# Three v tiles while the first weights arrive, maxima a step earlier, and a later last application

## The chip, the cores and the metric

One Trainium2 chip, eight cores, the same program on each, with its own share of the inputs; nothing is exchanged. A core has TensorE (PE, matrix products into PSUM), VectorE (DVE), ScalarE (ACT), GpSimd (POOL) and SyncE (SP), which here issues every DMA. The metric is the device time of one execution on the slowest core, in microseconds.

## The reference

64 graphs of 128 nodes with 512 features; each core takes eight. With `adj` a 0/1 matrix per graph:

```
h    = relu(layernorm(x))
edge = LN1(attn(q, k, v of h; mask = adj transposed) + h)          # layer 0, 8 heads of 64
node = LN2(attn(q2 of h; ek, ev of edge; mask = adj) + h)          # layer 1
out  = x + LN3(node + W2 gelu(W1 node + b1) + b2)                  # ffn 512 -> 2048 -> 512
```

`attn` is softmax(scores / 8, with masked entries at minus infinity) times the values; everything is float32, with biases, gains and shifts.

## The kernel before

**Tiling.** The eight graphs of a core form two groups of four (`GB`); a graph is one row block of 128 rows. A group runs through layer 0 and layer 1, and the ffn follows for both. The large products take each operand as a high and a low part (a rounded copy, and what is left), so that one product is three: high by high, high by low, low by high. A tile (128 by 512) sums four slices of the contraction, hence 12 matmuls; a half tile is 6 of them. Tiles alternate between two PSUM banks, so a tile waits until the last but one has been copied out, by ACT (q, k, q2, ek) or by DVE (v, ev).

**The opening.** SP loads four blocks of x, four quarters of w_v, then w_q, w_k and the rest. For a block of x: DVE takes its statistics (`ln_x`), POOL the norm factors, ACT applies norm and ReLU (`relu_x`, L669), PE transposes (L983), ACT copies the high part of h transposed (L679), DVE subtracts for the low part (`turn_lo`, L822). DVE makes the parts of w_v (L834, L828), ACT the high parts of the other weights (L698), DVE and POOL their low parts (L828, L606). PE runs dummy products (`warm`, L1031) before and between the transposes; then come the tiles `FIRST_TILES`: v of block 0, four of q, four of k.

**The attention layers.** A unit is one graph with four of its eight heads, so a layer of a group has eight units, and units 2b and 2b+1 belong to graph b. Per unit: PE makes scores (both units of a pair at once, L1058), DVE adds the mask and takes maxima (L889) and subtracts them (L893; together the step `shift`), ACT exponentiates (L747), PE transposes the probabilities (`pt`, L1067), ACT copies them (L736), PE multiplies with the values (`av`, L1080), DVE divides by the sum (`norm`, L901, L907), POOL adds h (`add_h`, L632). Once both units of a graph have been added, DVE takes the statistics of the row block (`ln_row`, L802), POOL makes factors (L593 to L597) and ACT applies them (`apply`, L753); ACT also recomputes h for the addition (`h_again`, L742).

**The order.** All engines follow one list that `attention_steps` and `ffn_steps` write out by hand; an engine takes those steps that concern it, in the list's order, and semaphores do the rest. Step v of a layer holds the maxima of unit v, the transpose and values of unit v - 1, and some half tiles of later projections to fill PE: `L0_HALVES` and `L1_HALVES` say how many. What is left over goes into the bridge from layer 0 to layer 1, where edge rows are transposed (`turn`, `turned`). In group 1 ACT and DVE also split pieces of w1 and w2 for the ffn (`prep_hi` L769, `prep_lo` L925), which SP loads into two buffers, each once its piece before the last has been split.

**The ffn.** 32 steps: ACT's GELU (L776, L780), DVE's split of the result (L932, L934), 12 down products on PE (L1023). The last row block of group 1, layer 1, is still normalised and applied at the start of these steps.

## Time and profile before

| | us |
|---|---|
| median of 3 runs | 406.09 (405.07 to 406.11) |
| the profiled execution | 406.05 |
| its span on the slowest core (core 6) | 404.1 |
| spans of the other cores | 402.0 to 404.0 |
| PE busy | 390.0 (97%) |
| DVE, ACT, POOL busy | 234.1 (58%), 175.4 (43%), 101.0 (25%) |
| mean granted clock of PE, by core | 0.995 to 0.999 |

A span runs from the first to the last instruction of a core; the execution's time holds some 2 us around it. Matmuls are pipelined and the profile models their ends, so a busy PE need not be one at its peak: the starts of successive matmuls tell more than the busy share. In the rows, times are microseconds from the start of the span, `x12` is a count, an arrow leads from operand to result, L with a number is the line of the kernel, and a bracket gives the idle time of the engine just before and what ended it. PEld is PE's loading of weights, which overlaps with PE; SPq is the issue of a DMA.

### The profile page before, as it was taken

How to read it: one execution, taken by the hardware profiler on the slowest of the kernel's cores; microseconds unless marked ns; L12 is line 12 of the kernel's file. 1: busy time of each engine (PE TensorE's matmuls, PEld its weight loads, DVE VectorE, ACT ScalarE, POOL GpSimd, SP SyncE). 2: the span in 40 equal slices, each digit the busy share in tenths (PEclk: the TensorE clock that was granted, in tenths of full speed). 3: DMA queues.
4: the chain of work that ended last, by engine and by line, in shares of the span. 5: the costliest groups of instructions: out<-in, count | busy, mean ns of one | idle time of the engine just before them, and what ended most of it. 6: DMA issues, size and time to landing. Idle time of an engine off the chain costs nothing. (4 is left out here: it accounts for less than half of the span.)

```text
span 404.1 us, 6060 instructions; the slowest of 8 cores (402.0 to 404.1 us)
## 1 busy us (share of the span) xinstructions
PE 390.0 (97%) x2132; PEld 327.3 (81%) x2132; DVE 234.1 (58%) x624; ACT 175.4 (43%) x312; POOL 101.0 (25%) x151
## 2 busy tenths in 40 slices
PE   8699999999999999999999999999999999999993
PEld 8478888878888888887888888788888888888882
DVE  3726777561455478965457765763892766322266
ACT  3437456735244557766735676532420111111032
POOL 3310033321022222231002322001970128900002
PEclk9999999999999999999999999999999999999997
DMA  8985001130003134261113412326300014000002
GB/s 189 317 247 185 2 27 28 28 105 0 2 26 94 63 106 107 81 188 47 54 52 93 115 57 78 105 78 131 105 0 0 28 52 114 18 0 0 2 0 104
DMA packets 18317, 30.55 MB, mean 76 GB/s; under 512 B 2032, under 2 KB 4080, under 8 KB 18288
## 3 DMA queue, kind: packets, MB, share of 16 engines
q1 hardware_dynamic: 18288, 30.18, 26.2%
q8 instruction: 17, 0.28, 0.3%
q14 instruction: 12, 0.10, 0.1%
HBM read 27.03 MB, written 3.15 MB: 75 GB/s over the span
## 5 line engine op out<-in xcount | busy, mean ns | idle before, releaser
L632 POOL TENSOR_TENSOR row<-row,h_row 128x256 f32<-128x256 f32 x32 | 23.9, 747 | 133.2 <-DVE row L907 133.2
L780 ACT ACTIVATE proj_k<-bank,bias_up 128x512 f32<-128x512 f32 x24 | 16.6, 691 | 79.6 <-PE bank L1014 79.6
L1014 PE MATMUL bank<-hT_hi,w_q_hi 128*128 128x512 f32 x96 | 39.6, 413 | 2.2 <-DVE w_q_lo L828 1.9
L1014 PE MATMUL bank<-hT_hi,w_q_lo 128*128 128x512 f32 x96 | 37.7, 392 | 0.0
L1014 PE MATMUL bank<-hT_lo,w_q_hi 128*128 128x512 f32 x96 | 37.4, 390 | 0.0
L932 DVE CAST act_hi<-proj_k 128x512 fp32r<-128x512 f32 x24 | 14.8, 617 | 36.7 <-PE bank L1023 36.1
L736 ACT ACTIVATE probT<-bank 128x512 f32<-128x512 f32 x32 | 19.1, 597 | 29.9 <-PE bank L1067 29.7
L889 DVE CUSTOM_DVE_ANT_0 prob<-bank,mask 128x128 f32<-128x128 f32 x128 | 29.4, 285 | 4.3 <-PE bank L1058 4.3
L747 ACT ACTIVATE prob<-prob 128x512 f32<-128x512 f32 x32 | 20.0, 626 | 22.9 <-DVE prob L893 22.9
L901 DVE RECIPROCAL recip<-bank 128x4 f32<-128x4 f32 x32 | 5.6, 176 | 34.6 <-PE bank L1080 34.4
L893 DVE TENSOR_TENSOR prob<-prob,peak 128x512 f32<-128x512 f32 x32 | 23.8, 745 | 1.1
L1014 PEld LDWEIGHTS bank<-hT_hi,w_q_hi 128*128 128x128 f32 x96 | 18.1, 188 | 6.5 <-issue 2.3
L934 DVE TENSOR_TENSOR act_lo<-proj_k,act_hi 128x512 fp32r<-128x512 f32 x24 | 22.5, 936 | 0.8
L1014 PEld LDWEIGHTS bank<-hT_hi,w_q_lo 128*128 128x128 f32 x96 | 18.0, 188 | 4.1
L1067 PE MATMUL bank<-ident,prob 128*128 128x128 f32 x128 | 20.1, 280 | 0.9 <-ACT prob L747 0.9
L1014 PEld LDWEIGHTS bank<-hT_lo,w_q_hi 128*128 128x128 f32 x96 | 18.1, 189 | 3.1
L1014 PE MATMUL bank<-hT_hi,w_k_hi 128*128 128x512 f32 x48 | 19.4, 404 | 0.0
L1014 PE MATMUL bank<-hT_hi,w_k_lo 128*128 128x512 f32 x48 | 18.8, 391 | 0.0
L1014 PE MATMUL bank<-hT_lo,w_k_hi 128*128 128x512 f32 x48 | 18.7, 389 | 0.0
L1080 PEld LDWEIGHTS bank<-val_v,probT 128*128 128x128 f32 x128 | 16.7, 191 | 1.3
L1080 PEld LDWEIGHTS bank<-val_ev,probT 128*128 128x128 f32 x128 | 16.7, 191 | 1.3
L1067 PEld LDWEIGHTS bank<-ident,prob 128*128 128x128 f32 x128 | 14.5, 145 | 3.6 <-ACT prob L747 1.2
(196 smaller groups left out, 1033.7 us busy)
## 6 DMA issues: line engine op xcount, KB each, us to landing
x_row<-in_ffn_w SPq DMA_DIRECT2D x32, 256.0 KB, 2.8
h_row<-in_x SPq DMA_DIRECT2D x18, 256.0 KB, 2.9
val_v<-in_x SPq DMA_DIRECT2D x8, 256.0 KB, 3.9
x_row<-in_x SPq DMA_DIRECT2D x6, 256.0 KB, 3.7
proj_q<-in_w_v SPq DMA_DIRECT2D x4, 256.0 KB, 7.4
proj_ek<-in_w_q SPq DMA_DIRECT2D x1, 1024.0 KB, 12.5
val_ev<-in_w_k SPq DMA_DIRECT2D x1, 1024.0 KB, 13.6
proj_q<-in_w_q SPq DMA_DIRECT2D x1, 1024.0 KB, 10.9
```

What stands on the lines that cost most here:

```text
L632: nc.gpsimd.tensor_tensor(dst, dst, parity_heads(h_row[b % 2][:, :], par), ALU.add).then_inc(s_add, 1)
L736: nc.scalar.activation(probT[:, :], ps_probT[:, :], ACT.Copy).then_inc(s_pt_evac, 1)
L747: nc.scalar.activation(prob[unit % 2][:, :], prob[unit % 2][:, :], ACT.Exp, scale=SCALE).then_inc(s_exp, 1)
L780: nc.scalar.activation(act_f(f), ps_tile[n % 2][:, :], ACT.Gelu, bias=bias_up[:, t:t + 1]).then_inc(s_gelu, 1)
L889: masked = nc.vector.tensor_tensor_reduce(dst[:, j, :], src[:, j, :], mask[layer][:, v // 2, :], 1.0, LOWEST, ALU.add, ALU.max, peak[:, un ...
L893: nc.vector.tensor_tensor(dst, dst, peak[:, unit % 2, :].unsqueeze(2).broadcast_to([P, HU, P]), ALU.subtract).then_inc(s_shift, 1)
L901: nc.vector.reciprocal(recip[:, par, :], src[:, :, HD]).then_inc(s_recip, 1)
L932: nc.vector.tensor_copy(hi, act_f(f)).then_inc(s_act_hi, 1)
L934: nc.vector.tensor_tensor(lo, act_f(f), hi.bitcast(F32), ALU.subtract).then_inc(s_act, 1)
L1014: last = nc.tensor.matmul(ps_tile[n % 2][:, :], lhsT, rhs, start=(k == 0 and i == 0), stop=(k == KT - 1 and i == 2))
L1067: last = nc.tensor.transpose(ps_probT[:, j * P:(j + 1) * P], prob[unit % 2][:, j * P:(j + 1) * P], ident[:, :])
L1080: last = nc.tensor.matmul(ps_av[par][:, j * HV:(j + 1) * HV], probT[:, j * P:(j + 1) * P], (val_ev if layer else val_v)[:, b, 2 * j + par, ...
```

## The change

It has four parts.

1. **Opening.** Loads go x0, x1, w_v quarter 0, x2, quarter 1, x3, quarters 2 and 3. The first tiles are v of blocks 0, 1 and 2 instead of block 0; PE does them in units of one block and one slice (three matmuls, `open_unit`) in the order of `OPEN_UNITS`, with the transposes of blocks 2 and 3 between them. The third v tile gets a bank of its own (`tile_bank`). ACT copies a transposed block ahead of the next block's ReLU; DVE takes blocks and quarters in the order of their loads; POOL makes the low part of w_v's last quarter.
2. **Maxima.** Scores of a pair are issued in the odd step before it, with the maxima of their first unit; the second unit's follow at the top of the next step. The exponential stands at the head of ACT's work of a step but for the copy of probabilities, `h_again` in the odd steps.
3. **Half tiles.** Layer 0 of group 0 has 10 of its own (8 within the steps), that of group 1 keeps 14 (11 within the steps instead of 12), and the bridge of group 1 takes two instead of one just ahead of the transpose of the last edge block.
4. **Ffn.** `apply` of the last row block moves from step 1 to step 2.

```
-LO_BY = {"pool": [(1, 2), (1, 3)]}
+LO_BY = {"pool": [(0, 3), (1, 2), (1, 3)]}
...
-FIRST_SPLITS = {1: 2, 4: 3, 6: 4, 7: 5}
-L0_TILES = (("v", 1), ("q2", 0), ("v", 2), ("q2", 1), ("v", 3), ("q2", 2), ("q2", 3))
+OPEN_V = 3
+FIRST_SPLITS = {OPEN_V: 2, OPEN_V + 3: 3, OPEN_V + 5: 4, OPEN_V + 6: 5}
+L0_TILES = ((("q2", 0), ("v", 3), ("q2", 1), ("q2", 2), ("q2", 3)),
+            (("v", 1), ("q2", 0), ("v", 2), ("q2", 1), ("v", 3), ("q2", 2), ("q2", 3)))
...
+FIRST_LOADS = (("x", 0), ("x", 1), ("w", 0), ("x", 2), ("w", 1), ("x", 3), ("w", 2), ("w", 3))
+OPEN_UNITS = ((0, 0), (0, 1), (1, 0), ("turn", 2), (1, 1), (0, 2), (1, 2), ("turn", 3), (0, 3), (1, 3),
+              ) + tuple((b, k) for b in range(2, OPEN_V) for k in range(KT))
...
-L0_HALVES = (2, 1, 2, 1, 2, 1, 2, 1)
+L0_HALVES = ((2, 0, 1, 1, 1, 1, 1, 1), (2, 1, 2, 1, 2, 1, 1, 1))
...
+        if v == 0:
+            out.append(("scores", unit))
+        if v == 0:
+            out.append(("shift", unit))
         if v % 2 == 0:
-            out.append(("scores", unit))
-        out.append(("shift", unit))
+            out.append(("shift", unit + 1))
...
             finish(unit - 1)
+        if v:
+            out.append(("exp", unit))
         if v % 2 == 0:
             if v >= 4:
                 out.append(("apply", run, v // 2 - 2))
...
-        if v % 2 == 0:
+        if v % 2 == 1:
             out.append(("h_again", run, v // 2))
+        if v == 0:
+            out.append(("exp", unit))
...
-        out.append(("exp", unit))
         if v in (3, 5, 7):
             out.append(("ln_row", run, (v - 3) // 2))
...
+        if v in (1, 3, 5):
+            out.extend([("scores", unit + 1), ("shift", unit + 1)])
-        half(L0_HALVES[v] if layer == 0 else 2 if last else L1_HALVES[v])
+        half(L0_HALVES[g][v] if layer == 0 else 2 if last else L1_HALVES[v])
...
             out.append(("apply", run, 3))
-            half(1)
+            half(2 if last else 1)
             out.append(("turn", "edge", g, 3))
...
-        if f == 1:
+        if f == 2:
             out.append(("apply", 3, 3))
...
+        def tile_bank(n):
+            return ps_av[n - 2] if 2 <= n < OPEN_V else ps_tile[n % 2]
...
-            for b in range(GB):
+            relu_x(0, 0)
+            for b in range(1, GB):
+                turn_hi("h", 0, b - 1)
                 relu_x(b, b, x_row if b < 2 else h_row)
-                if b:
-                    turn_hi("h", 0, b - 1)
             turn_hi("h", 0, GB - 1)
...
-            for b in range(GB):
-                ln_x(b, b, s_xin if b < 2 else s_xfirst, 16, x_row if b < 2 else h_row)
+            ln_x(0, 0, s_xin, 16)
+            ln_x(1, 1, s_xin, 16)
             split_first(0)
+            turn_lo("h", 0, 0)
+            ln_x(2, 2, s_xfirst, 16, h_row)
             split_first(1)
-            turn_lo("h", 0, 0)
+            turn_lo("h", 0, 1)
+            ln_x(3, 3, s_xfirst, 16, h_row)
             split_first(2)
-            turn_lo("h", 0, 1)
             turn_lo("h", 0, 2)
-            split_first(3)
             turn_lo("h", 0, 3)
...
-                    evac(TILE_NO[("v", 0, 0)])
+                    for b in range(OPEN_V):
+                        evac(TILE_NO[("v", 0, b)])
...
+            def open_unit(b, k):
+                pe.wait_ge(s_turn_lo[("h", 0)], b + 1)
+                wait_lo(pe, 0, k)
+                for i, (a, c) in enumerate(((0, 0), (0, 1), (1, 0))):
+                    last = nc.tensor.matmul(tile_bank(b)[:, :], hT[a][:, k, b * P:(b + 1) * P], (w_hi, w_lo)[c]["v"][:, k, :],
+                                            start=(k == 0 and i == 0), stop=(k == KT - 1 and i == 2))
+                if k == KT - 1:
+                    last.then_inc(s_tile, 1)
...
-            for b in range(GB):
+            for b in range(2):
                 pe.wait_ge(s_relu, b + 1)
-                turn(("h", 0), b, (x_row if b < 2 else h_row)[b % 2])
-                if b < GB - 1:
-                    warm(WARM_BETWEEN)
-            for n in range(len(FIRST_TILES)):
+                turn(("h", 0), b, x_row[b])
+                warm(WARM_BETWEEN)
+            for b, k in OPEN_UNITS:
+                if b == "turn":
+                    pe.wait_ge(s_relu, k + 1)
+                    turn(("h", 0), k, h_row[k % 2])
+                else:
+                    open_unit(b, k)
+            for n in range(OPEN_V, len(OPEN_TILES)):
                 half_tile(n, 0)
                 half_tile(n, 1)
```

## Rows read from the trace of the kernel before

**Rows 1.** The page: its head, parts 1 and 5

```profile
span 404.1 us, 6060 instructions; the slowest of 8 cores (402.0 to 404.1 us)
...
PE 390.0 (97%) x2132; PEld 327.3 (81%) x2132; DVE 234.1 (58%) x624; ACT 175.4 (43%) x312; POOL 101.0 (25%) x151
...
L1014 PE MATMUL bank<-hT_hi,w_q_lo 128*128 128x512 f32 x96 | 37.7, 392 | 0.0
```

**Rows 2.** Waits of PE: us in total, times, longest

```profile
PE bank L1014 <- DVE w_q_lo L828: 1.9, 1, 1.9
...
PE bank L1067 <- ACT prob L747: 0.9, 2, 0.5
```

**Rows 3.** Timeline of the opening: start, length, engine, line, operation

```profile
7.02 0.69 DVE L802 BATCH_NORM_STATS2 st_x<-h_row 128x6 f32<-128x512 f32 x1 [1.41 <-DMA h_row<-in_x]
...
7.59 0.81 ACT L669 ACTIVATE x_row<-x_row,ln_next 128x512 f32<-128x512 f32 x1 [0.58 <-POOL ln_next L597]
...
8.31 0.58 ACT L679 ACTIVATE hT_hi<-bank 128x512 fp32r<-128x512 f32 x1
...
9.28 1.06 PE L1031 MATMUL bank<-ident 128*128 128x128 f32 x8
...
10.49 0.99 POOL L595 TENSOR_TENSOR ln_next<-var_x,neg_half 128x1 f32<-128x1 f32 x1
...
17.02 2.19 ACT L698 ACTIVATE w_q_hi<-proj_ek 128x512 fp32r<-128x512 f32 x4 [2.49 <-DMA proj_ek<-in_w_q]
...
18.78 2.59 POOL L606 TENSOR_TENSOR w_q_lo<-proj_ek,w_q_hi 128x512 fp32r<-128x512 f32 x2 [5.98 <-ACT w_q_hi L698]
...
21.43 0.50 PE L1014 MATMUL bank<-hT_hi,w_q_hi 128*128 128x512 f32 x1 [0.27 <-POOL w_q_lo L606]
```

**Rows 4.** Timeline of PE at the first scores of group 0

```profile
41.35 1.34 PE L1058 MATMUL bank<-proj_k,proj_q 64*128 64x128 f32 x16
```

**Rows 5.** Busy time by window: PE, PEld, DVE, ACT, POOL, PEclk, DMA, GB/s

```profile
41.35:72.80 31.45, 31.45 (x230) 27.45 (x229) 24.17 (x101) 18.06 (x32) 8.55 (x18) 1.00 0.08 22
140.77:172.90 32.13, 32.13 (x237) 28.29 (x237) 27.16 (x107) 20.88 (x38) 8.92 (x17) 1.00 0.36 99
203.00:240.28 37.28, 36.34 (x246) 31.29 (x245) 25.55 (x101) 21.55 (x37) 7.40 (x15) 1.00 0.31 86
```

**Rows 6.** Timeline of PE: a lone half tile's first matmul, the next values

```profile
53.79 0.47 PE L1014 MATMUL bank<-w_v_hi,hT_hi 128*128 128x512 f32 x1
...
55.26 1.00 PE L1080 MATMUL bank<-val_v,probT 128*128 128x65 f32 x8
```

**Rows 7.** Groups by line, layer 0, group 0: busy us, mean ns, idle before

```profile
L845 DVE TENSOR_TENSOR val_v<-bank,bias_v 128x512 f32<-128x512 f32 x3 | 2.0, 678 | 1.3 <-PE bank L1014 1.3
L595 POOL TENSOR_TENSOR ln_row<-var_row,neg_half 128x1 f32<-128x1 f32 x3 | 1.7, 569 | 0.2
```

**Rows 8.** Timeline of DVE in the bridge of group 0

```profile
79.97 0.69 DVE L802 BATCH_NORM_STATS2 st_row<-row 128x6 f32<-128x512 f32 x1 [0.84 <-POOL row L632]
```

**Rows 9.** Timelines of ACT and PE in group 1, layer 1

```profile
223.16 0.63 ACT L769 ACTIVATE w_q_hi<-x_row 128x512 fp32r<-128x512 f32 x1 [2.79 <-DMA x_row<-in_ffn_w]
...
224.17 0.80 ACT L753 ACTIVATE row<-row,ln_row 128x512 f32<-128x512 f32 x1
224.87 0.80 ACT L742 ACTIVATE h_row<-h_row,ln_cur 128x512 f32<-128x512 f32 x1
225.58 0.62 ACT L747 ACTIVATE prob<-prob 128x512 f32<-128x512 f32 x1
...
226.25 0.33 PE L1067 MATMUL bank<-ident,prob 128*128 128x128 f32 x1 [0.49 <-ACT prob L747]
```

**Rows 10.** Timeline of PE in the bridge of group 1

```profile
184.23 0.55 PE L983 MATMUL bank<-ident,row 128*128 128x128 f32 x3 [0.75 <-ACT row L753]
```

**Rows 11.** Timelines of ACT and PE at the start of the ffn

```profile
250.52 0.82 ACT L753 ACTIVATE row<-row,ln_row 128x512 f32<-128x512 f32 x1 [3.85 <-POOL ln_row L597]
...
253.70 0.50 PE L1023 MATMUL bank<-w_ek_hi,act_hi 128*128 128x512 f32 x1 [0.81 <-DVE act_lo L934]
```

More of the change, by code:

```diff
@@ L133, in attention_steps @@
         if u == 0:
-            tiles(L0_TILES)
+            tiles(L0_TILES[g])
         if u == LAYER_UNITS:
@@ L244, in attention_steps @@
                 prep(2)
-            half(3)
+            half(len(halves))
     if last:
@@ L499, in _ @@
         def _(sp):
-            for b in range(GB):
-                dst, landed = (x_row, s_xin) if b < 2 else (h_row, s_xfirst)
-                sp.dma_start(dst[b % 2][:, :], x_v[0, b]).then_inc(landed[b % 2], 16)
+            first_pieces = w["v"].rearrange("(k p) n -> p k n", p=P)
+            for what, i in FIRST_LOADS:
+                if what == "x":
+                    dst, landed = (x_row, s_xin) if i < 2 else (h_row, s_xfirst)
+                    sp.dma_start(dst[i % 2][:, :], x_v[0, i]).then_inc(landed[i % 2], 16)
+                else:
+                    sp.dma_start(stage_of["v"][:, i, :], first_pieces[:, i, :]).then_inc(s_first[i], 16)
             for i, kind in enumerate(W_ORDER):
@@ L508, in _ @@
                 pieces = w[kind].rearrange("(k p) n -> p k n", p=P)
-                if i == 0:
-                    for k in range(KT):
-                        sp.dma_start(stage_of[kind][:, k, :], pieces[:, k, :]).then_inc(s_first[k], 16)
-                else:
+                if i > 0:
                     sp.dma_start(stage_of[kind], pieces).then_inc(s_stage[i % 3], 16)
@@ L711, in evac @@
                     bias = col[:, COL[kind], m:m + 1]
-                nc.scalar.activation(dst, ps_tile[n % 2][:, :], ACT.Identity, bias=bias).then_inc(s_evac[n % 2], 1)
+                nc.scalar.activation(dst, tile_bank(n)[:, :], ACT.Identity, bias=bias).then_inc(s_evac[n % 2], 1)
             def keep():
                 nc.scalar.activation(ln_cur[:, :, :], ln_next[:, :, :], ACT.Copy).then_inc(s_keep, 1)
-            for b in range(GB):
+            relu_x(0, 0)
+            for b in range(1, GB):
+                turn_hi("h", 0, b - 1)
                 relu_x(b, b, x_row if b < 2 else h_row)
-                if b:
-                    turn_hi("h", 0, b - 1)
             turn_hi("h", 0, GB - 1)
@@ L726, in _ @@
             act.wait_ge(s_const, 32)
-            for n in range(len(FIRST_TILES)):
+            for n in range(len(OPEN_TILES)):
                 evac(n)
@@ L844, in evac @@
                 dst = (val_v if kind == "v" else val_ev)[:, b, :, 0:HD]
[L845 removed]
+                nc.vector.tensor_tensor(dst, tile_bank(n)[:, :].rearrange("p (h d) -> p h d", h=H),
                                         bias_row[kind][:, :].rearrange("p (h d) -> p h d", h=H),
@@ L855, in _ @@
             nc.vector.memset(val_v[:, :, :, HD:HV], 1.0).then_inc(s_ones, 1)
-            for b in range(GB):
-                ln_x(b, b, s_xin if b < 2 else s_xfirst, 16, x_row if b < 2 else h_row)
+            ln_x(0, 0, s_xin, 16)
+            ln_x(1, 1, s_xin, 16)
             split_first(0)
+            turn_lo("h", 0, 0)
+            ln_x(2, 2, s_xfirst, 16, h_row)
             split_first(1)
-            turn_lo("h", 0, 0)
+            turn_lo("h", 0, 1)
+            ln_x(3, 3, s_xfirst, 16, h_row)
             split_first(2)
-            turn_lo("h", 0, 1)
             turn_lo("h", 0, 2)
-            split_first(3)
             turn_lo("h", 0, 3)
-            for i, k in LO_BY["dve"][KT:]:
+            for i, k in LO_BY["dve"][KT - 1:]:
                 split_lo(i, k)
@@ L1033, in _ @@
             warm(WARM_UPS)
-            for b in range(GB):
+            for b in range(2):
                 pe.wait_ge(s_relu, b + 1)
-                turn(("h", 0), b, (x_row if b < 2 else h_row)[b % 2])
-                if b < GB - 1:
-                    warm(WARM_BETWEEN)
-            for n in range(len(FIRST_TILES)):
+                turn(("h", 0), b, x_row[b])
[4 more added lines that the diff above has]
+                    turn(("h", 0), k, h_row[k % 2])
+                else:
+                    open_unit(b, k)
+            for n in range(OPEN_V, len(OPEN_TILES)):
                 half_tile(n, 0)
```

8 lines of the change are left out of this document (4 added, 4 removed).

## The prediction

> **What bounds the kernel now.** I read the page first. TensorE (PE) is busy for 97% of the span of 404.1 us, VectorE (DVE) for 58% [rows 1]. PE is the bound, so the views that matter show what PE still waits for. Its waits are few; the largest are a first q tile that waits for the low part of w_q and two transposes of probabilities that wait for an exponential [rows 2]. A bracket counts idle time from the modelled end of the matmul before, 0.39 us after its start [rows 1], while matmuls of 512 columns start 0.23 us apart: 87 of them, from 21.43 on, fill the time until the first scores at 41.35, 19.92 us [rows 3, 4], 0.229 each. So a stall of PE is 0.16 us longer than its bracket. Then I went through the timeline of the opening [rows 3], the sums of the attention layers by window [rows 5] and the neighbourhood of each stall.
>
> Two kinds of time can go: the stalls after the opening, and the opening itself, in which PE warms up on dummy products and then has one v tile (12 matmuls) to do before w_q is there; q's first tile waits 1.9 us [rows 2], and PE runs without holes from 21.43 only [rows 3]. The cores end between 402.0 and 404.1 us [rows 1]; I work on the slowest. The profiled execution took 406.05 us, 1.95 more than its span; the median is 406.09.
>
> **The change part by part.**
>
> *Two more v tiles in the opening.* 24 matmuls (v tiles 1 and 2 of group 0) leave the first layer. A half tile standing by itself costs 1.47 us of PE's time [rows 6]; step 1 loses its half tile wholly (1.47), and steps 2, 4 and 6 lose one of two, 6 x 0.229 = 1.38 each: together 5.6 us off that layer. What do they cost in the opening? PE's work is the same, so the price is how much later q's tiles run without holes.
> Loads: SP issues eight as before, in another order. The third landed at 7.0 (x's third block) [rows 3]; now the third is w_v's first quarter, and x's third and fourth blocks come one and two places later. What lies behind them in SP's queue, w_q first, does not move, since the bytes ahead are the same. The load of w_q2 waits for the low part of w_v's last quarter, about a microsecond later than now; its split on ACT stands behind q's fourth tile, some 10 us further on, which covers that (beyond it, each us late is one on k's tiles).
> ACT: the copy of a transposed block now goes ahead of the next block's ReLU. The ReLU of the second block ran at 7.59, the copy of the first at 8.31 [rows 3]; turned round, the copy runs from about 8.1 to 8.7 and the ReLU to 9.5, 1.1 us later. PE transposes the second block from 9.55 to 10.1, then runs 4 dummy products (1.06 [rows 3]): the first v matmuls start at about 11.2.
> From there: 36 matmuls x 0.229 = 8.2, and the transposes of the third and fourth block in between, about 0.45 each: 20.3 if nothing is late. Late may be two things. First, the low part of the last quarter, which POOL now makes: 1.3 us (half of 2.59 [rows 3]), behind the fourth block's norm factors. That block is loaded two places later, so I put POOL's end near 16.8, and PE's arrival there near 16.4. Second, the first q tile needs its bank, which v tile 1 held: DVE frees it only behind two low parts of w_q. ACT began to split w_q at 17.02 [rows 3], on its landing; now the last copy of h stands ahead, to about 17.9. Then 0.6 to the first high part, 1.3 for two low parts, two copies of v at 0.68 [rows 7]: about 21.2. I take 21.2 for the start of q, between 20.3 (nothing late) and 22.5 (POOL's factors and subtraction both slow). q and k need 96 x 0.229 = 22.0: first scores at 43.2 against 41.35 [rows 4], +1.85, bounds +0.95 and +3.15. Moving the tiles is worth 5.6 - 1.85 = 3.75.
>
> The trace has a POOL instruction that took 0.99 at 10.49 [rows 3] and 0.57 in the layers [rows 7]. The Trainium skill, "SBUF — State Buffer", section "Who interferes with whom", has a VectorE operation with two SBUF inputs and a reading GpSimd operation exclude each other, the later one waiting out the earlier; this speaks against giving POOL the last low part, and the stretched row agrees with it. By that rule POOL's subtraction could wait out one of DVE's, about 0.7, and the time would be 0.7 above my sum.
>
> *The first layer of group 0 with fewer tiles.* PE's 31.45 us from the first scores to the last transpose of the layer [rows 5] become 25.85. Does another engine become the limit? DVE was busy for 24.17 [rows 5]; two of three copies of v go (1.36 [rows 7]). The moves add waits: the statistics of a row block now stand right behind its second normalisation, where maxima used to stand between, so DVE waits for POOL's addition of h, 0.84 where the trace already has that order [rows 8], in steps 3, 5 and 7: 2.5. Sum 24.17 - 1.36 + 2.5 = 25.3, just under 25.85, with gaps between instructions to come. Behind a waiting statistic stand the maxima of the next pair, and the scores of the pair after it (a scores bank is written again once its maxima are taken). Their lead is one step, about 3.2 us, so a late maximum is mostly absorbed; I take 0.5 us of stall, with 0 and 2.5 (all three waits on PE's path) as bounds.
>
> *Maxima in the step of their scores, exponential ahead of application and ReLU of h.* In group 1, layer 1, ACT stood waiting for a load of w1/w2 until 223.16, then came a copy, an application (0.80) and the ReLU of h (0.80) before the exponential at 225.58, for which PE's transpose waited until 226.25 [rows 9]. The load's wait is not removed, but the exponential now comes right after the copy, and its shifted scores are ready a step earlier: 1.6 us is more than the stall. Two such stalls make 0.9 by brackets [rows 2], plus 0.16 each: 1.2. ACT's ReLU of h moves to the odd step, still ahead of POOL's addition there. In that layer DVE is busy for 25.55 of 37.28 [rows 5], so three waits of 0.84 more stay hidden. Gain 1.2, bounds 0 (if the load, not the order, sets it) and 1.2.
> The same waits in group 1, layer 0: DVE 27.16 of 32.13 [rows 5]; here a low part of a weight, about 0.6, stands ahead of the statistics and covers most of each wait. 27.16 + 4 x 0.25 is well under 30.75 (32.13 less the half tile that leaves). Cost nothing; with the cover gone, 4 x 0.84 = 3.4 more fill it to the brim.
>
> *One half tile later in group 1.* It moves from step 6 of layer 0 to just ahead of the last edge block's transpose, where PE waits 0.75 + 0.16 = 0.91 for the application [rows 10]. The half tile is 1.4 long, so the wait goes: 0.9, bounds 0 and 0.9.
>
> *The last application one ffn step later.* ACT waited for POOL's factors until 250.52, with the GELU of step 2 behind it, and PE's down product waited 0.81 + 0.16 = 0.97 [rows 11]. With the GELU first, DVE can split at about 250, ahead of PE's need at 252.7 (253.70 - 0.97); the application itself is needed only at step 12. Next behind it is the GELU of step 3, at about 252, with its split due one step of 12 products (2.75) after that need, at 255.5. No DMA issue goes with it (only group 0's application is stored). Gain 0.97, bounds 0.7 and 1.0.
>
> Sum on the slowest core: -5.6 + 1.85 + 0.5 - 1.2 - 0.9 - 0.97 = -6.3. 406.05 - 6.3 = **399.7 us**.
>
> **The rivals.**
> *DVE becomes the bound of both first layers.* For it: 25.3 against 25.85 leaves no room for gaps. Against it: the lead of a step. Then group 0 pays 2.5 instead of 0.5 and group 1 about 1: 402.7.
> *The loads bound the opening.* PE is ready at 11.2 and the quarters of w_v come one by one later than it needs them. For it: DVE waited 1.41 for the third load [rows 3]. Against it: w_q, behind all eight in the queue, is there at 17.02 [rows 3]. If q starts at 22.5 to 23.5, the time is 401 to 402.
> *All goes better.* q starts at 20.3 and the first layer has no stall: 399.7 - 0.9 - 0.5 = 398.3.
> *Slower.* One mechanism: DVE, in order, waits for POOL in each of the three odd steps of both first layers with the maxima hung up behind it, and wait and statistics (0.84 + 0.9) end on PE's path each time: 6 x 1.74 = 10.4, net +4, 410 us. It decides when four of the six reach PE. In layers 1 DVE has a third of its time free [rows 5], so it ends there. The lead of a step speaks against it.
> *It does nothing.* The stalls reappear one step on, as the loads of w1/w2 are unmoved, and the opening returns what the layer gains: 405 to 407.
>
> **How the numbers follow.** Forecast (398.7 to 401) 0.62; better still 0.13; DVE bound 0.10; loads 0.09; nothing 0.03; slower 0.03. A difference under 0.3%, 1.2 us, can't be told from none. Faster 0.94, same 0.03, slower 0.03. Range 398.0 to 402.6: it leaves out the worst of the DVE rival, the last two, and little below.
>
> **What would show it.** Right: first v matmul near 11 and no wait for a low part of w_q at PE; first scores near 43; some 26 us from there to the last transpose of the first layer, with DVE nearly full; no wait of PE for an exponential after 200 us, none for the edge row, none for the low part of an activation. Wrong: holes in PE between the v matmuls that end on a DMA or on POOL; scores that wait for DVE in the first layer; an exponential still late behind a load. If first scores come after 46, the opening has lost what I count on.

## The result, and the profile after

The changed kernel took 402.06 us (median of four runs, 401.97 to 402.27) against 406.1 before: a ratio of 0.9906 (95% interval 0.9892 to 0.992). It is faster, as forecast, but by 4.0 us where 6.3 were forecast (399.7): inside the range, near its upper end, and outside the band that the prediction held likeliest (398.7 to 401). Executions in which the cores of a die ran at a lower clock (0.82 to 0.93, 422 to 460 us) are left out of all medians and ratios here. The profiled execution took 401.97; its slowest core is now core 4. Lines of the kernel have moved: a tile's matmul L1014 is now L1035 (L1045 in the opening), scores L1094, transposes of probabilities L1103, values L1116, maxima L910, statistics L821, POOL's addition L651 and its factors L612 to L616, ACT's copy of the edge block L711, of probabilities L755 and its exponential L766. In the other kernels below they are some lines off; the operation and the names tell them.

The page's head and part 1, as [rows 1] (of core 1, which ends within 0.03 us of core 4):

```profile
span 399.9 us, 6053 instructions; the slowest of 8 cores (399.0 to 399.9 us)
PE 389.3 (97%) x2124; PEld 325.2 (81%) x2124; DVE 233.0 (58%) x623; ACT 174.9 (44%) x312; POOL 107.4 (27%) x152
```

The cores now end within 0.9 us of each other; before it was 2.1. PE is still the bound. What it waits for, as [rows 2] (us in total, times, longest):

```profile
PE bank L1004 <- ACT x_row L688: 1.6, 2, 1.1
PE bank L1062 <- POOL ident L606: 1.6, 1, 1.6
PE bank L1116 <- ACT probT L755: 0.7, 3, 0.3
PE bank L1045 <- POOL w_v_lo L625: 0.5, 1, 0.5
PE bank L1094 <- DVE peak L910: 0.3, 1, 0.3
```

The waits for the low part of w_q, for the exponential, for the edge row and for act_lo are gone; three that were not there before have come: values that wait for the copy of probabilities, a v tile that waits for POOL, scores that wait for a maximum. As a bracket starts at a modelled end, the sum of the view is too small to judge by; the starts are better. The table cuts the time at starts of PE's instructions: first scores, first scores of each layer, last values, last matmul.

| stage | before, core 6 | after, core 4 | difference | forecast | median core |
|---|---|---|---|---|---|
| to the first scores | 41.35 | 42.92 | +1.57 | +1.85 | 40.30 to 42.75: +2.45 |
| layer 0 and bridge, group 0 | 60.65 | 56.74 | -3.91 | -5.1 | 60.66 to 56.74: -3.92 |
| layer 1, group 0 | 38.77 | 38.98 | +0.21 | 0 | 38.77 to 39.01: +0.24 |
| layer 0 and bridge, group 1 | 62.23 | 62.05 | -0.18 | -0.9 | 62.25 to 62.05: -0.20 |
| layer 1, group 1, to its last values | 41.30 | 40.75 | -0.55 | -1.2 | 41.30 to 40.36: -0.94 |
| from there to the last matmul | 152.92 | 151.76 | -1.16 | -0.97 | 152.91 to 151.78: -1.13 |
| sum | | | -4.02 | -6.3 | |

The sum is the whole difference at PE's last matmul (397.22 to 393.20). The opening and the ffn came out 0.3 and 0.2 better than forecast; the attention layers miss 1.2, 0.2, 0.7 and 0.65, together 2.8. Less the 0.5, that is the 2.3 us between forecast and result. The timelines of PE and POOL in the opening, as [rows 3, 4] (start, length, engine, line, operation):

```profile
10.85 0.48 PE L1045 MATMUL bank<-w_v_hi,hT_hi 128*128 128x512 f32 x1
...
13.39 0.99 POOL L614 TENSOR_TENSOR ln_next<-var_x,neg_half 128x1 f32<-128x1 f32 x1
...
15.46 1.27 POOL L625 TENSOR_TENSOR w_v_lo<-proj_q,w_v_hi 128x512 fp32r<-128x512 f32 x1
...
16.88 0.47 PE L1045 MATMUL bank<-w_v_hi,hT_hi 128*128 128x512 f32 x1 [0.49 <-POOL w_v_lo L625]
...
21.07 0.39 PE L1035 MATMUL bank<-hT_hi,w_q_hi 128*128 128x512 f32 x1
...
42.92 1.34 PE L1094 MATMUL bank<-proj_k,proj_q 64*128 64x128 f32 x16
```

First v matmul at 10.85 (forecast 11.2), POOL's low part at 16.73 (16.8), q at 21.07 (21.2), scores at 42.92 (43.2). The first layer of group 0, in a table by window as [rows 5] (PE, PEld, DVE, ACT, POOL busy, then clock, DMA share, GB/s), and the timelines of DVE and PE in it:

```profile
42.92:70.42 27.50, 26.99 (x205) 23.24 (x205) 21.82 (x98) 17.59 (x31) 8.33 (x17) 1.00 0.08 21
```

```profile
55.64 0.69 DVE L821 BATCH_NORM_STATS2 st_row<-row 128x6 f32<-128x512 f32 x1 [1.67 <-POOL row L651]
...
60.28 1.16 PE L1094 MATMUL bank<-proj_k,proj_q 64*128 64x128 f32 x14 [0.25 <-DVE peak L910]
...
64.03 0.69 DVE L821 BATCH_NORM_STATS2 st_row<-row 128x6 f32<-128x512 f32 x1 [1.67 <-POOL row L651]
...
66.39 0.88 PE L1116 MATMUL bank<-val_v,probT 128*128 128x65 f32 x6 [0.25 <-ACT probT L755]
...
71.20 0.69 DVE L821 BATCH_NORM_STATS2 st_row<-row 128x6 f32<-128x512 f32 x1 [0.84 <-POOL row L651]
```

The stretch is 27.50 us where 25.85 + 0.5 was forecast. DVE is busy for 21.82 of it and waits for POOL for 4.2; the two make 26.0, so it is not full. DVE waits for POOL in the three odd steps, as forecast, but twice for 1.67, not 0.84. The scores of step 5 began at 59.54 with two of their sixteen, and the other fourteen followed at 60.28 only; from their start to that of the next tile it is 1.82, where undisturbed scores take 1.09. In step 6 the half tile and the wait behind it fill 1.90 instead of 1.47.

### The profile page after: what moved, and what is told of

It reads as the page before. It is cut to its first block and busy times, and to the rows that moved or that the text cites. A ratio compares the mean times of both kernels' runs of the same rounds, so it can differ in the third digit from the quotient of the medians.

```text
span 399.9 us, 6053 instructions; the slowest of 8 cores (399.0 to 399.9 us)
## 1 busy us (share of the span) xinstructions
PE 389.3 (97%) x2124; PEld 325.2 (81%) x2124; DVE 233.0 (58%) x623; ACT 174.9 (44%) x312; POOL 107.4 (27%) x152
## 5 line engine op out<-in xcount | busy, mean ns | idle before, releaser
L651 POOL TENSOR_TENSOR row<-row,h_row 128x256 f32<-128x256 f32 x32 | 26.0, 812 | 136.6 <-DVE row L928 136.6
L1035 PE MATMUL bank<-hT_hi,w_q_hi 128*128 128x512 f32 x96 | 39.6, 412 | 0.0
L1035 PE MATMUL bank<-hT_hi,w_q_lo 128*128 128x512 f32 x96 | 37.6, 392 | 0.0
L1035 PE MATMUL bank<-hT_lo,w_q_hi 128*128 128x512 f32 x96 | 37.5, 390 | 0.0
L910 DVE CUSTOM_DVE_ANT_0 prob<-bank,mask 128x128 f32<-128x128 f32 x128 | 29.5, 286 | 4.5 <-PE bank L1094 4.3
L755 ACT ACTIVATE probT<-bank 128x512 f32<-128x512 f32 x32 | 19.1, 596 | 26.9 <-PE bank L1103 26.7
L766 ACT ACTIVATE prob<-prob 128x512 f32<-128x512 f32 x32 | 20.0, 626 | 14.0 <-DVE prob L914 13.8
L914 DVE TENSOR_TENSOR prob<-prob,peak 128x512 f32<-128x512 f32 x32 | 22.1, 692 | 1.1
L955 DVE TENSOR_TENSOR act_lo<-proj_k,act_hi 128x512 fp32r<-128x512 f32 x24 | 21.5, 895 | 0.8
L1035 PEld LDWEIGHTS bank<-hT_hi,w_q_lo 128*128 128x128 f32 x96 | 18.0, 188 | 4.1
L1035 PEld LDWEIGHTS bank<-hT_hi,w_q_hi 128*128 128x128 f32 x96 | 18.0, 188 | 4.0
L1035 PEld LDWEIGHTS bank<-hT_lo,w_q_hi 128*128 128x128 f32 x96 | 18.1, 188 | 3.1
L1103 PE MATMUL bank<-ident,prob 128*128 128x128 f32 x128 | 19.5, 275 | 0.0
L1035 PE MATMUL bank<-hT_hi,w_k_hi 128*128 128x512 f32 x48 | 19.5, 406 | 0.0
L1035 PE MATMUL bank<-hT_hi,w_k_lo 128*128 128x512 f32 x48 | 18.8, 391 | 0.0
L1035 PE MATMUL bank<-hT_lo,w_k_hi 128*128 128x512 f32 x48 | 18.7, 390 | 0.0
L1116 PEld LDWEIGHTS bank<-val_v,probT 128*128 128x128 f32 x128 | 16.5, 191 | 2.6 <-ACT probT L755 1.4
L1116 PEld LDWEIGHTS bank<-val_ev,probT 128*128 128x128 f32 x128 | 16.7, 191 | 1.9 <-ACT probT L755 0.7
L821 DVE BATCH_NORM_STATS2 st_row<-row 128x6 f32<-128x512 f32 x16 | 11.1, 692 | 11.8 <-POOL row L651 11.8
## 6 DMA issues: line engine op xcount, KB each, us to landing
proj_q<-in_w_q SPq DMA_DIRECT2D x1, 1024.0 KB, 11.2
```

What stands on the lines that cost most here:

```text
L651: nc.gpsimd.tensor_tensor(dst, dst, parity_heads(h_row[b % 2][:, :], par), ALU.add).then_inc(s_add, 1)
L755: nc.scalar.activation(probT[:, :], ps_probT[:, :], ACT.Copy).then_inc(s_pt_evac, 1)
L766: nc.scalar.activation(prob[unit % 2][:, :], prob[unit % 2][:, :], ACT.Exp, scale=SCALE).then_inc(s_exp, 1)
L821: nc.vector.bn_stats(st, src).then_inc(s_bn, 1)
L910: masked = nc.vector.tensor_tensor_reduce(dst[:, j, :], src[:, j, :], mask[layer][:, v // 2, :], 1.0, LOWEST, ALU.add, ALU.max, peak[:, un ...
L914: nc.vector.tensor_tensor(dst, dst, peak[:, unit % 2, :].unsqueeze(2).broadcast_to([P, HU, P]), ALU.subtract).then_inc(s_shift, 1)
```

## The experiments

The stages of the kernels, as medians over the eight cores, in the table's cuts:

| kernel | opening | layer 0, g 0 | layer 1, g 0 | layer 0, g 1 | layer 1, g 1 | ffn | median us |
|---|---|---|---|---|---|---|---|
| before | 40.30 | 60.66 | 38.77 | 62.25 | 41.30 | 152.91 | 406.1 |
| changed | 42.75 | 56.74 | 39.01 | 62.05 | 40.36 | 151.78 | 402.06 |
| open_alone | 42.63 | 57.45 | 38.77 | 62.25 | 41.10 | 152.91 | 405.16 |
| order_alone | 40.23 | 60.84 | 39.01 | 62.45 | 40.51 | 152.89 | 405.84 |
| late_alone | 40.11 | 60.64 | 38.77 | 61.89 | 40.62 | 151.78 | 404.24 |
| rows_after_maxima | 42.69 | 55.79 | 39.01 | 62.07 | 40.33 | 151.79 | 401.44 |
| add_before_factors | 42.74 | 55.80 | 39.01 | 62.03 | 40.45 | 151.79 | 401.45 |
| copy_first | 42.95 | 57.53 | 39.01 | 62.17 | 40.19 | 151.78 | 403.13 |
| two_halves_in_six | 42.72 | 55.67 | 39.01 | 61.47 | 40.63 | 151.79 | 400.46 |
| scores_after_half | 42.60 | 56.64 | 38.95 | 61.97 | 40.44 | 151.81 | 401.94 |
| third_tile_early | 42.55 | 56.73 | 39.01 | 62.03 | 40.16 | 151.80 | 402.37 |
| no_warm | 42.91 | 56.74 | 39.01 | 62.02 | 40.42 | 151.79 | 402.44 |
| three_moves | 43.06 | 55.25 | 39.01 | 61.47 | 40.43 | 151.81 | 400.56 |
| five_moves | 42.60 | 55.25 | 38.95 | 62.05 | 41.34 | 151.80 | 401.3 |

Stages repeat to some 0.05 us where an edit does not touch them, except the opening (0.3) and layer 1 of group 1, which both hang on loads: the latter has 40.62 to 41.30 in the old order of maxima, 40.16 to 40.63 in the new one (five_moves apart). So an edit is read from its stage, and the time of the slowest core beside it.

**One part at a time.** open_alone: the changed opening and group 0's half tiles, in the order of before. order_alone: the maxima and the exponential (scores, `shift`, `exp` and `h_again` as in the change), in the kernel before. late_alone: the bridge's half tile and the ffn's application, in the kernel before.

```
 open_alone, against the changed kernel:
-L0_HALVES = ((2, 0, 1, 1, 1, 1, 1, 1), (2, 1, 2, 1, 2, 1, 1, 1))
+L0_HALVES = ((2, 0, 1, 1, 1, 1, 1, 1), (2, 1, 2, 1, 2, 1, 2, 1))
...
-        if v in (1, 3, 5):
-            out.extend([("scores", unit + 1), ("shift", unit + 1)])
...
-            half(2 if last else 1)
+            half(1)
...
-        if f == 2:
+        if f == 1:
 order_alone, against the kernel before:
...
+        if v in (1, 3, 5):
+            out.extend([("scores", unit + 1), ("shift", unit + 1)])
...
 late_alone, against the kernel before:
-L0_HALVES = (2, 1, 2, 1, 2, 1, 2, 1)
+L0_HALVES = ((2, 1, 2, 1, 2, 1, 2, 1), (2, 1, 2, 1, 2, 1, 1, 1))
...
-            half(1)
+            half(2 if last else 1)
...
-        if f == 1:
+        if f == 2:
```

> The kernel before with the new opening and group 0's fewer half tiles alone; order of maxima, bridge and ffn as before. Theory A (the fewer tiles pay only because the maxima come a step earlier): PE has 2.7 us between the scores and the transpose that needs them (transpose 0.41, half tile 1.47, values 0.84), while maxima, subtraction and exponential with an application and a ReLU of h ahead on ACT take some 4 us, so about 1.3 us of stall per pair, 4 to 5 in the layer: 404.5 to 406. Theory B (the order is not needed, the layer runs without stalls in either): the whole gain of the tiles, some 4 us: 402.

> The kernel before with the new order of scores, maxima, exponential and ReLU of h alone. The prediction's sum: -1.2 us, from the two stalls of group 1, layer 1: 404.9. Theory A (scores right behind a transpose cost PE more in changes of kind, about 0.1 us a pair, twelve pairs, and a copy of probabilities is late in step 6 of layer 0): that takes nearly all of it back: 405.6 to 406.2.

> The kernel before with the half tile moved to the bridge of group 1 and the last application one ffn step later, nothing else. By the prediction's terms -0.9 - 0.97: 404.2. If step 6 of group 1 misses its half tile (a copy of edge rows on ACT stands ahead of the copy of probabilities, 1.5 us): 0.4 less, 404.6.

Measured: 405.16 (ratio 0.9973, 0.9961 to 0.9986), 405.84 (0.9998, 0.9985 to 1.001) and 404.24 (0.9952, 0.9936 to 0.9969). The parts give 0.3%, nothing and 0.5%, together somewhat less than the whole's 0.9%; the intervals do not tell the sum from the whole, but the stages show a reason why it is less. PE's waits in open_alone, the same on every core:

```profile
47.97 1.11 PE L1108 MATMUL bank<-val_v,probT 128*128 128x65 f32 x8 [0.83 <-ACT probT L747]
59.97 0.66 PE L1095 MATMUL bank<-ident,prob 128*128 128x128 f32 x4 [0.42 <-ACT prob L758]
67.59 0.66 PE L1095 MATMUL bank<-ident,prob 128*128 128x128 f32 x4 [0.39 <-ACT prob L758]
```

With step 1's half tile gone, the new order has the next pair's scores between the transpose of probabilities and the values; the old order has nothing there, and the values wait. Two transposes then wait for the later exponential of the old order. So the new order saves 0.7 in this layer (57.45 to 56.74). The time is in Theory A's range, but not its 4 to 5 us of stalls: the three make 1.6 by brackets, 2.1 with 0.16 for each, and the rest of what the tiles save is spent in the opening. By itself the order gives back 0.2 in each of three layers and saves something in layer 1 of group 1: 0.8 against the kernel before, but 0.1 against late_alone, whose order there is the old one. What is sure is that no core waits for an exponential there in the new order, and that 7 of 8 cores do before, and in late_alone. In all there is no gain, as Theory A of order_alone had it. late_alone's 404.24 meets the 404.2 of the prediction's terms by luck, since on the median core 0.7 of the gain is in layer 1 of group 1, which the edit leaves alone. It gets -1.13 in the ffn and only -0.36 in the bridge: the edge row is not waited for any more, but step 6, which gave the half tile up, now has a wait of its own (0.40 by its bracket, 0.55 by starts, and 0.91 - 0.55 = 0.36):

```profile
168.11 0.66 PE L1067 MATMUL bank<-ident,prob 128*128 128x128 f32 x4 [0.40 <-ACT prob L747]
```

**Why the first layer's scores are late.** Two edits of the changed kernel that take different things away: in rows_after_maxima the statistics stand behind the next pair's maxima, so that the maxima do not queue behind a waiting instruction; in add_before_factors POOL's addition stands ahead of the factors of x.

```
 rows_after_maxima:
-        if v in (3, 5, 7):
-            out.append(("ln_row", run, (v - 3) // 2))
...
         if v in (1, 3, 5):
             out.extend([("scores", unit + 1), ("shift", unit + 1)])
+        if v in (3, 5, 7):
+            out.append(("ln_row", run, (v - 3) // 2))
 add_before_factors:
-        if first and u in (2, 4):
-            out.append(("ln_x", (u - 2) // 2))
...
             values(unit - 1)
+        if first and u in (2, 4):
+            out.append(("ln_x", (u - 2) // 2))
```

> The kernel after with the statistics of a row block behind the next pair's maxima in steps 3, 5 and 7 instead of ahead of them. Theory A (DVE's wait for POOL's addition, 1.67 us in the trace, holds up the maxima and by them the scores at 59.5): that stall of 0.7 us goes, 401.4. Rival (DVE is simply full, whatever its order): the stall stays or moves on, 402.0.

> The changed kernel, and in it the statistics of x for group 1 (DVE) and their norm factors (POOL) in steps 2 and 4 of group 0's first layer stand behind POOL's addition of h instead of ahead of it. Theory A (the scores stall of group 0's first layer comes from DVE waiting 1.67 us twice for an addition that stands behind POOL's factors, where the prediction counted 0.84): the bracket of DVE's row statistics at 55.6 and 64.0 falls to about 0.84, the scores' wait of 0.73 at 59.5 to 0.2 or less, layer 0 with its bridge from 56.74 to about 56.0, and the time from 402.06 to 401.4. Rival B (the addition itself is late because its values are late, the factors ahead of it do not matter): brackets of 1.67 stay, 56.7, and 402.0.

Measured: 401.44 (0.9884, 0.9866 to 0.9902) and 401.45 (0.989, 0.9867 to 0.9914), the stage at 55.79 and 55.80, with no wait of the scores left in either. POOL's timeline in the changed kernel shows the queue, and the timelines of POOL and DVE in add_before_factors what is left of it:

```profile
53.60 0.22 POOL L612 TENSOR_SCALAR var_x<-mv_x 128x1 f32<-128x1 f32 x1 [1.80 <-DVE mv_x L823]
53.91 0.57 POOL L614 TENSOR_TENSOR ln_next<-var_x,neg_half 128x1 f32<-128x1 f32 x1
54.65 0.27 POOL L616 TENSOR_SCALAR ln_next<-mv_x,ln_next 128x1 f32<-128x1 f32 x1 [0.18 <-POOL ln_next L614]
54.87 0.73 POOL L651 TENSOR_TENSOR row<-row,h_row 128x256 f32<-128x256 f32 x1
```

```profile
53.12 0.73 POOL L651 TENSOR_TENSOR row<-row,h_row 128x256 f32<-128x256 f32 x1 [1.40 <-DVE row L928]
```

```profile
53.88 0.69 DVE L821 BATCH_NORM_STATS2 st_row<-row 128x6 f32<-128x512 f32 x1
```

In the changed kernel POOL waits 1.80 for DVE's moments of x, makes the factors, and adds only then, at 54.87; DVE, which made those moments, waits for the addition until 55.64. With the addition first it begins at 53.12, beside DVE's statistics of x, and DVE's wait of 1.67 is gone altogether, not down to 0.84 as expected: the statistics of x fill it. Theory A of both runs, which names the wait for POOL as the cause, holds; that DVE is simply full does not, since rows_after_maxima leaves it the same work and removes the stall by order alone.

**Step 6.** ACT copies the edge block (1.51 us) and then the probabilities:

```profile
64.34 1.51 ACT L711 ACTIVATE proj_ek<-bank,col 128x128 f32<-128x128 f32 x4 [0.59 <-PE bank L1004]
65.73 0.61 ACT L755 ACTIVATE probT<-bank 128x512 f32<-128x512 f32 x1
```

A lone half tile (64.50 to 65.97) does not cover the two. copy_first puts the edge copy behind the copy of probabilities and the exponential; two_halves_in_six gives step 6 its second half tile back, from step 3 in group 0 and step 2 in group 1, on top of rows_after_maxima.

```
 copy_first:
-        if u == 6:
-            out.append(("turned", "edge", g, 0))
...
         if v:
             out.append(("exp", unit))
+        if u == 6:
+            out.append(("turned", "edge", g, 0))
 two_halves_in_six:
-L0_HALVES = ((2, 0, 1, 1, 1, 1, 1, 1), (2, 1, 2, 1, 2, 1, 1, 1))
+L0_HALVES = ((2, 0, 1, 0, 1, 1, 2, 1), (2, 1, 1, 1, 2, 1, 2, 1))
```

> The kernel after with the edge copy of step 6 (four ACT instructions, 1.5 us together) behind the copy of probabilities and the exponential instead of ahead of them, in both groups. Theory A (with one half tile instead of two in step 6 that copy no longer fits beside PE's work, and the values wait 0.43 for the probabilities in each first layer): both waits go, 401.2. Rival (ACT is late there for other reasons, or the edge rows become late in the bridge): no gain, 402.

> The version with the row statistics behind the next maxima (401.44 us), and in it step 6 of layer 0 keeps two half tiles in both groups; the half tile comes from step 3 in group 0 and from step 2 in group 1. Theory A (ACT's copy of the edge block, 1.51 us, stands ahead of the copy of probabilities in step 6, and a lone half tile of 1.47 us does not cover both): the values of step 6 no longer wait (0.43 in each group), layer 0 with its bridge falls from 55.8 to about 55.3 in group 0 and from 62.1 to about 61.6 in group 1, and the time to 400.6. Rival B (the cover is only moved: the step that gives the half tile up shows a wait of its own): both stages stay within 0.2 of 55.8 and 62.1 and the time is 401.4, or above it.

copy_first was a miss: 403.13 (0.9932, 0.9907 to 0.9956). The values of step 6 do not wait any more, but the next unit's transposes and values do, and layer 0 of group 0 grows to 57.53:

```profile
70.07 0.66 PE L1103 MATMUL bank<-ident,prob 128*128 128x128 f32 x4 [0.38 <-ACT prob L766]
72.65 1.11 PE L1116 MATMUL bank<-val_v,probT 128*128 128x65 f32 x8 [0.54 <-ACT probT L755]
```

two_halves_in_six took 400.46 (0.9871, 0.9846 to 0.9896). In group 1 the stage fell from 62.07 to 61.47, and the waits of step 6 are gone: Theory A. In group 0 it fell by 0.12 only, since the scores of step 5, whose step 3 gave the half tile up, are held again (1.57 long, where 1.16 is undisturbed): Rival B, there.

```profile
58.17 1.57 PE L1094 MATMUL bank<-proj_k,proj_q 64*128 64x128 f32 x16
```

**The cost of the order.** In an odd step of the changed kernel PE goes from values to transposes, to scores and then to a half tile; before it went from values to scores, to transposes, to a half tile. Transposes ahead of scores take 0.54 from start to start, behind them 0.41; by starts, the pair's sequence is 0.07 longer in the new order, three times in a layer. scores_after_half puts the half tile between.

```
-        if v in (1, 3, 5):
-            out.extend([("scores", unit + 1), ("shift", unit + 1)])
         half(L0_HALVES[g][v] if layer == 0 else 2 if last else L1_HALVES[v])
+        if v in (1, 3, 5):
+            out.extend([("scores", unit + 1), ("shift", unit + 1)])
```

> The kernel after with the next pair's scores (and their maxima) behind the half tiles of the odd step instead of ahead of them. Theory A (PE pays for changes of kind: a transpose ahead of scores costs 0.18 more than ahead of a half tile): layer 1 of group 0, which has no stalls, takes 38.8 us again instead of 39.0, and the layers 0 gain the same 0.2 unless the later maxima cost more there: 401.3 to 402. Rival (the 0.24 has another source): layer 1 stays at 39.0.

Measured: 401.94 (0.9892, 0.9876 to 0.9908); layer 1 of group 0 38.95, nearer to the rival. Only 0.06 of the 0.24 comes back, so scores right behind transposes explain a quarter of it at most. That the 0.24 comes with the new order is shown (39.01 in every kernel that has it but for those with scores behind the half tile, 38.77 in every one that has not); what makes it up is argued only.

**The opening.** third_tile_early does the third v tile's first three slices ahead of the last slice of the first two tiles, while POOL makes the low part; no_warm leaves out the dummy products behind the second block's transposes.

```
 third_tile_early:
-OPEN_UNITS = ((0, 0), (0, 1), (1, 0), ("turn", 2), (1, 1), (0, 2), (1, 2), ("turn", 3), (0, 3), (1, 3),
-              ) + tuple((b, k) for b in range(2, OPEN_V) for k in range(KT))
+OPEN_UNITS = ((0, 0), (0, 1), (1, 0), ("turn", 2), (1, 1), (0, 2), (1, 2), ("turn", 3), (2, 0), (2, 1), (2, 2), (0, 3), (1, 3), (2, 3))
 no_warm:
                 turn(("h", 0), b, x_row[b])
-                warm(WARM_BETWEEN)
+                if b == 0:
+                    warm(WARM_BETWEEN)
```

> The kernel after with three slices of the third v tile ahead of the last slices of the first two. Theory A (PE stands 0.65 us for the last quarter's low part from POOL while the third block's work is ready): first scores 0.65 earlier, at 42.1 on the median core, 401.4. Rival (q then waits for its own weights or for the bank that v tile 1 holds, whose copy comes later): first scores stay at 42.7.

> The kernel after without the four dummy products behind the second transpose of the opening. If they only fill time: first v matmul at 10.1 instead of 10.9, and first scores up to 0.8 earlier, 401.3. Rival (the low parts of w_v and of h come one by one, so PE waits for them instead, and for POOL's last part in any case): first scores within 0.2 of 42.75, 402.

Measured: 402.37 (0.9903, 0.9883 to 0.9923) and 402.44 (0.9905, 0.9878 to 0.9931): no gain from either, the rival in both. third_tile_early brought the median core's first scores from 42.75 to 42.55, not the 0.65 expected and no more than the opening varies by itself; no_warm's first v matmul ran at 10.13 on its slowest core, but the next one waited 0.69 for DVE's low part and the last quarter 0.51 for POOL's. Behind the first matmul the opening is a chain over DVE and POOL, so a hole that is closed at one place opens at the next. On one core of third_tile_early and one of copy_first the first scores came at 44.64 and 45.63; this is DVE's timeline of the latter:

```profile
10.49 0.43 DVE L853 CAST w_v_hi<-proj_q 128x512 fp32r<-128x512 f32 x1 [4.63 <-DMA proj_q<-in_w_v]
```

In the changed kernel that instruction, on w_v's first quarter, ran at 7.14. There the load came 3.4 us later, and the first scores 2.7. In the profiled execution of before the first scores of all cores lie between 39.4 and 41.35.

**Together.** three_moves has rows_after_maxima, the half tiles of two_halves_in_six and add_before_factors; five_moves has third_tile_early and scores_after_half as well.

```
 three_moves = rows_after_maxima + L0_HALVES of two_halves_in_six + add_before_factors
 five_moves  = three_moves + third_tile_early + scores_after_half
```

> The changed kernel with three moves: row statistics behind the next maxima, two half tiles in step 6 of both first layers, and the statistics and factors of x behind POOL's addition. The first two alone gave 400.46 us, with 55.67 us for layer 0 and bridge of group 0, in which the scores of step 5 (58.17) take 1.50 instead of 1.09, since step 3 has given up its half tile. Theory A (those scores wait for maxima that are late behind DVE's work on x): with DVE's waits for POOL shortened they wait no more, the stage falls to about 55.25 and the time to 400.0. Rival B (the two moves on DVE remove the same stall and do not add up): 55.7 and 400.4.

> The three moves, and two more: the third v tile's products of the first three quarters run ahead of the last quarter's, and scores of a pair stand behind the half tile of their step. Theory A (each keeps the gain that it showed by itself on the median core: 0.2 in the opening, 0.06 to 0.1 in each layer): 0.4 less than three_moves, 399.6. Rival B (the opening is set by loads that come late on one core, as in two runs where first scores came at 44.6 and 45.6 on one core): median first scores at 42.55, but the slowest core gives it back, 400 to 402.

Measured: 400.56 (0.9848, 0.9826 to 0.987) and 401.3 (0.9868, 0.9845 to 0.9891). three_moves has the stage at 55.25, as Theory A had it: the scores of step 5 run undisturbed in 1.16. Its time is not told apart from that of two_halves_in_six: its opening, which neither edit touches, came 0.3 later in the profiled execution and took most of the 0.4 back. By its ratio it is the best of the versions run, 1.5% under the kernel before, though the intervals of the two overlap. In five_moves neither theory had the place: the opening shows no gain of its own (42.60, which scores_after_half has without the edit), and layers 0 and 1 of group 1 lost 0.6 and 0.9. In layer 0 a wait of step 6's values for DVE's copy of v is on all eight cores (0.37 to 0.47 by brackets). A little ahead of that copy a subtraction of the maxima took 1.26 where 0.69 is usual; what makes it longer stands at the end. These are PE and DVE on core 4:

```profile
168.15 1.08 PE L1115 MATMUL bank<-val_v,probT 128*128 128x65 f32 x8 [0.37 <-DVE val_v L863]
```

```profile
164.48 1.26 DVE L913 TENSOR_TENSOR prob<-prob,peak 128x512 f32<-128x512 f32 x1
...
167.32 0.68 DVE L863 TENSOR_TENSOR val_v<-bank,bias_v 128x512 f32<-128x512 f32 x1
```

A second stall in that layer, on PE and then on ACT, is on core 4 alone:

```profile
160.37 1.11 PE L1115 MATMUL bank<-val_v,probT 128*128 128x65 f32 x8 [0.76 <-ACT probT L754]
```

```profile
159.20 0.63 ACT L787 ACTIVATE w_k_hi<-x_row 128x512 fp32r<-128x512 f32 x1 [2.69 <-DMA x_row<-in_ffn_w]
```

ACT, in order, stands 2.69 us before a load of w1/w2, and the copy of probabilities queues behind it. In layer 1 of group 1 the values wait for that copy once or twice on every core, and on core 4 both copies stand behind such a load. Why the loads come later in this version, and which of the two added moves makes the copy of v late, was not tried out, and stays open.

## Why the prediction was right, and where it was wrong

The time fell into the range and the direction is right, but the gain is 4.0 of the 6.3 forecast. The layers came out 2.8 worse and the opening and the ffn 0.5 better.

*The opening: times right, one reason wrong.* The first v matmul, POOL's subtraction, the start of q and the first scores all fell within 0.4 us of their forecast. But q was to start at 21.2 because its bank would be free only then. The bank was free at 20.17, when DVE's two copies ended, as ACT began on w_q at 17.02 and not at 17.9:

```profile
17.02 2.18 ACT L717 ACTIVATE w_q_hi<-proj_ek 128x512 fp32r<-128x512 f32 x4
```

```profile
18.89 1.28 DVE L864 TENSOR_TENSOR val_v<-bank,bias_v 128x512 f32<-128x512 f32 x2
```

What set 21.07 is POOL's low part: the 18 products behind it start at 16.88 and run without a hole into q. By the prediction's own numbers that way gives 16.8 + 18 x 0.229 = 20.9; that both ways lead so near to 21.2 is luck. The hole before the last quarter, put at 0.4 (16.4 to 16.8), is 0.65 by starts. The rule weighed there, from the Trainium skill, "SBUF — State Buffer", section "Who interferes with whom", did not bite on POOL's subtraction: 1.27 at 15.46 is half of the 2.59 of [rows 3], since no subtraction of DVE ran beside it. On POOL's power for the norm factors just ahead the trace agrees with it: 0.99 at 13.39, beside a subtraction of DVE, against 0.57 in the layers. That core 6, the slowest before, owed this in part to a late opening was not seen: its first scores came at 41.35, the median core's at 40.30. So the opening cost 1.57 from slowest core to slowest core, but 2.45 on the median core, and the span of the slowest core fell by 4.2 us, that of the median core by 3.3. Which core was the slowest helped the forecast here.

*The first layer's stall: mechanism right, size wrong.* It was put at 0.5. The scores stalled for 0.73 in step 5, and the stage gained 0.95 when the cause was taken away. The step that failed is the price of DVE's wait, 0.84 in three odd steps, "where the trace already has that order" [rows 8]. That row is from the bridge, where POOL has nothing ahead of the addition. In steps 2 and 4 of group 0 it has the norm factors of x, 1.27 us from 53.60 to 54.87, and the wait was 1.67 twice. The prediction listed POOL's queue for the opening, but not here; with 1.67 the sum for DVE is 24.17 - 1.36 + 4.2 = 27.0, over PE's 25.85, and the rival of DVE as the bound would have been likelier. The rest of the miss in this stage is step 6, next, and 0.2 for the order: three_moves, without both stalls, has 55.25, where 60.65 - 5.6 makes 55.05.

*One half tile later in group 1: wrong.* Its gain was put at 0.9 and was 0.2 to 0.36. The wait of [rows 10] went, as forecast, but the price of the half tile in step 6 was left out: there it covered ACT's copy of the edge block and the copy of probabilities, 2.1 us, and a single one does not. The same cover was taken away in group 0 when step 6 went from two half tiles to one. two_halves_in_six shows it: 0.6 comes back in group 1 when step 2 gives the half tile instead. So -0.9 for the edge row, +0.6 for step 6 and +0.2 for the order make -0.1, near the -0.2 measured.

*Maxima and exponential: half right.* Layer 1 of group 1 gained 0.55 on the slowest core and 0.94 on the median, where 1.2 was forecast. No exponential is waited for, on any core; how much of the gain is the order's is open between 0.1 and 0.8, as order_alone and late_alone showed. What remains on core 4 is a wait of the values at 222.94 for ACT's copy (0.37 with the 0.16), behind a late load such as [rows 9] showed; two other cores have one later in the layer, five have none:

```profile
221.77 0.63 ACT L788 ACTIVATE w_q_hi<-x_row 128x512 fp32r<-128x512 f32 x1 [2.36 <-DMA x_row<-in_ffn_w]
222.31 0.58 ACT L755 ACTIVATE probT<-bank 128x512 f32<-128x512 f32 x1
```

The prediction had said that the load's wait is not removed, and then counted the whole stall as gone: the order moves the exponential ahead, but not the copy. The five cores without a wait take 40.16 to 40.43, near the 40.1 that the forecast makes of 41.30; what failed is that the copy of probabilities, which stays behind the load, was not counted. For the order on PE itself the prediction had no term (its "cost nothing" is about DVE's waits): it costs 0.2 to 0.24 in each of the other layers, as order_alone shows without the rest of the change.

*The ffn: right.* 1.13 to 1.16 against 0.97; where the other 0.2 comes from is open. ACT applies at 247.89 still behind POOL, and DVE's split no longer waits for it.

Of the rivals, the loads (401 to 402) come nearest to the time, but q started at 21.07, not at 22.5 or later; this rival showed in two other runs, each on one core. DVE as the bound of the first layers (402.7) had the place right in group 0: the wait cost 0.95 there against the 0.5 of the forecast, but by the order of DVE's work, not because DVE was full. In group 1 it did not come.

## What to carry to other kernels

A duration of a wait belongs to the place it is read from: before it is used elsewhere, list what the releasing engine has queued ahead of the releasing instruction there. A piece of filler work is worth what it covers, so its price is not its length alone: where it is taken from, look for the copy that ran beside it. A wait that one core shows is not yet the reason why a stage got longer; look whether all cores show it. And where the slowest core was slow through one stage, compare medians over the cores stage by stage, since the next change may meet another core.

## What the runs showed of the hardware

POOL's addition and DVE's subtraction of the maxima, each with two operands in SBUF, did not run side by side at full speed; whichever began later was held. In rows_after_maxima it is once DVE and once POOL:

```profile
54.53 0.74 POOL L651 TENSOR_TENSOR row<-row,h_row 128x256 f32<-128x256 f32 x1
...
61.75 1.24 POOL L651 TENSOR_TENSOR row<-row,h_row 128x256 f32<-128x256 f32 x1
```

```profile
54.63 1.19 DVE L914 TENSOR_TENSOR prob<-prob,peak 128x512 f32<-128x512 f32 x1
...
61.71 0.69 DVE L914 TENSOR_TENSOR prob<-prob,peak 128x512 f32<-128x512 f32 x1
```

DVE's 0.69 became 1.19 where POOL had begun 0.10 us earlier, and POOL's 0.74 became 1.24 where DVE had begun 0.04 earlier: 0.5 us each time. Over all cores and kernels of this document 409 such pairs overlap, 337 with DVE as the later one and 72 with POOL; in each the later one is longer by what the first still had to run, less 0.04 to 0.16 us. This agrees with the Trainium skill, "SBUF — State Buffer", section "Who interferes with whom": a VectorE instruction with two SBUF inputs contends with a GpSimd instruction that reads SBUF, and the later one waits. So a DVE sum near its limit is not only busy time and waits; which of the two engines starts first also counts.
